# A graph network kernel: kept one-hots per item in the first stage, node stages in groups of four columns, folded layernorms, two best by two maxima

## Chip, cores and metric
One core of one Trainium2 chip runs the whole program. The metric is device time in microseconds (us), the median of the runs of one kernel. Time that a profile shows is from one profiled execution.

## What is computed
N = 3125 nodes with 256 features, E = 50,000 edges sorted by target (dst). Four parts, each added to x:

```python
edge_index = stack([src, dst])
x = x + gcn(_layernorm(x))   # h = xl @ w; deg; sum over edges of h[src] * dis[src] * dis[dst]; two gates
x = x + ffn0(_layernorm(x))  # graph attention over 32,768 other edges -> 16 sums -> layernorm
                             # -> 4 scores -> top 2 of 4 experts, gelu MLP 256-512-256
x = x + gnn1(_layernorm(x))  # z = xl @ W.T; softmax over the edges of a target; sum alpha * z[src]
x = x + ffn1(_layernorm(x))  # layernorm again * gamma + beta -> 8 scores -> top 2 of 8 experts
```

The layernorm of the first line of each part has no scale; ffn1 applies a second one with gamma and beta to its result.

## The kernel before
Nodes lie on P = 125 partitions by J = 25 columns. Every stage is a block with a program of its own for each engine (SP queues transfers, POOL gathers, PE multiplies, DVE and ACT do the rest); each block ends with a barrier of all engines, and order within an engine is the order written. `Link` makes DVE wait for its own last instruction.

- `constants`, then `block_gcn` (L190 to L497), the first stage. Edges stand in T1 = 400 columns of Q1 = 125. DVE turns src and dst into high and low digits (node = 25 * high + low). `lo_one_hot` (L409) makes two one-hots of 26 for all edges. `hi_one_hot` (L413) makes a one-hot of 128 for 40 columns at a time: 10 times to count degrees (PE L336) and again 10 times in the main loop. A round of that loop compares a line of the high digits of src, broadcast to all partitions from DRAM in two buffers (SP L283, DVE L441), looks up h * dis in three bf16 parts (PE L350), takes the value out (L451, L458), splits it (L459 to L463), multiplies three payloads (L465) and adds up (PE L357). The end grows x (L493, L497).
- `block_gat_tables` (L555): `layernorm_stats` and `layernorm_apply` for 25 columns, then 50 transposes on PE, copies on ACT, and only then 50 products of 16 columns (L603). DVE copies the result at L615.
- `block_gat_edges`: the loop over other edges, then `top2_gates` (L529 to L552): it ranks each score against every other one.
- `block_experts`: `route` (L889) makes prefix sums by doubling (L902, L903), positions and gates; `invert` (L933) makes one-hots (L953 to L956), which PE multiplies (L1136) into the list of rows of each expert's tiles; then a loop over tiles (52, later 56) with `weights`, `turned` (L1219, transposed rows out of PSUM) and `finish` (L1226).
- `block_z`: `WindowTables` first finds items, i.e. pairs of 128 edges and a window of 125 targets (415 of them), from the degrees (`vector_items`), gathers src, dst and edge values of each item (POOL L1324 to L1326) and turns them (`vector_rows`, `tensor_rows`); beside it a layernorm, transposes and the product z (PE L1458).
- `block_windows`: gathers z rows of each item (POOL L1568) and adds them up by window.
- `block_router`: two layernorms of 25 columns, gamma and beta (L1788, L1789), transposes, 50 products of 8 columns (L1774), `top2_gates` with 8 scores, then `block_experts` with 8 experts.

Of the kernel before, what the change touches and what calls it, by code (L numbers as in the profile page):

```python
# [14 lines left out]
BF16 = mybir.dt.bfloat16  # L15
# [5 lines left out]
N = 3125  # L21
# [40 lines left out]
assert IP <= I4 * 128  # L62
XS = 4
# [6 lines left out]
BN = 6  # L70

# [79 lines left out]

def three_parts(v, link, parts, rest, value):
# [8 lines left out]
def constants(nc, c):  # L161

    with ExitStack() as ctx:
# [4 lines left out]
        chain = m.sem("const_chain")  # L168
        with nc.Block() as block:

            @block.gpsimd
            def _(pool):
                pool.iota(row_i[:], pattern=[[1, 128]], base=0, channel_multiplier=0).then_inc(iotas, 1)
# [16 lines left out]
def block_gcn(nc, c, io):  # L190

    with ExitStack() as ctx:
        m = Memory(nc, ctx, "gcn_")
        rows_i = m.sb("rows_i", [R1, 2, C1, Q1], I32)
        rows_f = m.sb("rows_f", [R1, 2, C1, Q1])
        rows_hi = m.sb("rows_hi", [R1, 2, C1, Q1])
        rows_lo = rows_f
        rows_hi_b = m.sb("rows_hi_b", [R1, C1, Q1], BF16)
        dst_hi2 = m.sb("dst_hi2", [Q1, T1, 2], BF16)
        lo2 = m.sb("lo2", [Q1, 2, T1, 2], BF16)  # L200
        lo_hot = m.sb("lo_hot", [Q1, 2, T1, J2], BF16)
        hi_line = m.sb("hi_line", [128, 2, GG * Q1], BF16)
        hi_hot_t = m.sb("hi_hot_t", [P, 2, GG * Q1 + 4], BF16)
        hi_hot = m.sb("hi_hot", [Q1, 2, GG, 128], BF16)
        found = m.sb("found", [Q1, GG, J])
        val = m.sb("val", [Q1, GG])
        val_rest = m.sb("val_rest", [Q1, GG])
        val_b = m.sb("val_b", [Q1, 3, GG, 2], BF16)
        payload = m.sb("payload", [Q1, 2, GG, 3, J2], BF16)
# [6 lines left out]
        prod = m.sb("prod", [P, 4, D])  # L216
# [6 lines left out]
        sums = m.sb("sums", [P, 3, J])  # L223
# [9 lines left out]
        gate1 = m.sb("gate1", [P, D])  # L233
        zeros = m.sb("zeros", [1, D])
# [3 lines left out]
        ps_deg = m.ps("ps_deg", [128, J2])  # L238
        ps_sum = m.ps("ps_sum", [128, 3 * J2])
        ps_gate = m.ps("ps_gate", [128, D + 8])  # L240

        x_in, edges_in, gcn_in, gate_in = (m.sem(n) for n in ("x_in", "edges_in", "gcn_in", "gate_in"))
        hi_ready, hi_out = m.sem("hi_ready"), m.sem("hi_out")
        line_in = [m.sem(f"line_in{i}") for i in range(2)]
        ids_ready, ids_turned = m.sem("ids_ready"), m.sem("ids_turned")
        var_ready, std_ready, shift_ready = m.sem("var_ready"), m.sem("std_ready"), m.sem("shift_ready")
        xl_ready, mean_sum, mean_row_ready = m.sem("xl_ready"), m.sem("mean_sum"), m.sem("mean_row_ready")
# [3 lines left out]
        hot_ready, hot_free = m.sem("hot_ready"), m.sem("hot_free")  # L251
        deg_summed = m.sem("deg_summed")
        hot_t_ready, looked_up, looked_free = m.sem("hot_t_ready"), m.sem("looked_up"), m.sem("looked_free")
        payload_ready, all_summed = m.sem("payload_ready"), m.sem("all_summed")
        spa_in, spa_ready = m.sem("spa_in"), m.sem("spa_ready")
        zeroed, table_out = m.sem("zeroed"), m.sem("table_out")
        chain = m.sem("gcn_chain")
        half = GG // 2
        with nc.Block() as block:

            @block.sync
            def _(sp):
                sp.dma_start(rows_i[:, 0, :, :], io["src"].rearrange("(c r q) -> r c q", r=R1, q=Q1)).then_inc(edges_in, 16)
                sp.dma_start(rows_i[:, 1, :, :], io["dst"].rearrange("(c r q) -> r c q", r=R1, q=Q1)).then_inc(edges_in, 16)
                for part in PARTS:
                    sp.dma_start(c.x[part], io["x"].rearrange("(p j) d -> p j d", j=J)[part]).then_inc(x_in, 16)
# [1619 lines left out]
```

## Time and profile before
| what | value |
|---|---|
| median of 3 runs | 1903.91 us (1899.88 to 1905.93) |
| the profiled execution: its own time | 1895.71 us |
| its span, first to last instruction | 1893.9 us |
| PE busy | 1225.8 us (65%) |
| DVE busy | 1344.2 us (71%) |
| POOL busy | 910.1 us (48%) |
| ACT busy | 317.7 us (17%) |
| mean granted TensorE clock | 0.797 |

Each stage has a different engine that sets its pace, so the busy shares of the span say little; the timeline of each stage has to be read. "Idle before" behind a row is the time for which the engine stood still before it, and what released it. A clock of 1.00 is 2.4 GHz, 0.50 is 1.2 GHz.

### The profile page before, as it was taken

Reading aid. Unit: us, or ns where it says so; the run is one execution under the profiler, and the core shown is the slowest. Engines: PE = TensorE matmul, PEld = TensorE weight load, DVE = VectorE, ACT = ScalarE, POOL = GpSimd, SP = SyncE. Lnnn points to the kernel's source line nnn. Section 1 sums busy time; section 2 is a strip of 40 time slices with the busy share of each in tenths; the row PEclk is TensorE's granted clock in tenths of the full one; section 3 lists DMA queues with packets and bytes.
Section 4 is the critical chain, followed back from the end, with each engine's and each line's share of the span. In section 5 each row is a group of like instructions: output and inputs, shape, how many; then the busy total and the mean of one; then the engine's idle time right before and its main releaser. Section 6 shows DMA issues by size and latency. Waiting matters only on the chain. (4 is left out here: it accounts for less than half of the span.)

```text
span 1893.9 us, 28774 instructions
## 1 busy us (share of the span) xinstructions
PE 1225.8 (65%) x8026; PEld 893.1 (47%) x8027; DVE 1344.2 (71%) x2897; ACT 317.7 (17%) x738; POOL 910.1 (48%) x913
## 2 busy tenths in 40 slices
PE   1555255888888289994443767666666505499991
PEld 0455243444443178994333333334434305399991
DVE  6899837999998667775746888766666794644444
ACT  1100100000000034441210111111111001144440
POOL 0000027777774056662247777777777400155550
PEclk9666556999999689997675998877777655699996
DMA  5041022111113034446369543333444252022227
GB/s 141 21 144 63 29 68 38 31 34 35 34 31 111 12 95 135 135 131 171 114 200 361 130 107 107 107 106 107 107 107 107 62 206 68 23 70 71 70 66 214
DMA packets 80332, 187.93 MB, mean 99 GB/s; under 512 B 21204, under 2 KB 39503, under 8 KB 78310
## 3 DMA queue, kind: packets, MB, share of 16 engines
q0 software_dynamic: 38960, 86.81, 17.9%
q1 hardware_dynamic: 41290, 100.27, 17.0%
q14 instruction: 61, 0.50, 0.1%
q8 instruction: 21, 0.34, 0.1%
HBM read 156.06 MB, written 31.36 MB: 99 GB/s over the span
## 5 line engine op out<-in xcount | busy, mean ns | idle before, releaser
L1568 POOL DMA_INDIRECT windows_ring<-z_table,tables_src_i x415 | 397.2, 957 | 163.8 <-issue 123.2
L1592 PE MATMUL windows_part<-windows_ring,windows_prob 128*125 128x257 f32 x830 | 317.4, 517 | 155.2 <-DVE windows_acc L1685 138.2
L1592 PEld LDWEIGHTS windows_part<-windows_ring,windows_prob 128*125 128x125 f32 x830 | 181.2, 246 | 291.2 <-issue 268.7
L708 POOL DMA_INDIRECT gat_edges_ring<-h_table,gat_edges_src_i x256 | 250.2, 977 | 88.2 <-issue 77.7
L750 PE MATMUL gat_edges_ps_sum<-gat_edges_payload,gat_edges_hi_hot 128*125 128x500 f32 x512 | 240.3, 626 | 58.9 <-DVE gat_edges_payload L829 58.8
L1115 POOL DMA_INDIRECT L_ffn_xs<-x_rows,L_ffn_from_i x108 | 120.8, 1119 | 244.8 <-DVE L_ffn_to_i L968 212.5
L1153 PEld LDWEIGHTS L_ffn_ps_h<-L_ffn_xs_t,L_ffn_w_now 128*128 128x128 f32 x1728 | 210.6, 194 | 17.2 <-issue 6.8
L1153 PE MATMUL L_ffn_ps_h<-L_ffn_xs_t,L_ffn_w_now 128*128 128x128 f32 x1728 | 215.4, 278 | 4.6 <-DVE L_ffn_xs_t L1219 4.5
L1163 PE MATMUL L_ffn_ps_y<-L_ffn_w_all,L_ffn_hidden_s 128*128 x864 | 204.0, 379 | 0.0
L1126 POOL DMA_INDIRECT y_rows<-L_ffn_y,L_ffn_to_i x108 | 126.6, 1172 | 146.1 <-DVE L_ffn_y L1226 146.1
L1685 DVE TENSOR_TENSOR windows_acc<-windows_part,windows_acc 125x257 f32 x415 | 176.8, 426 | 21.7 <-issue 5.8
L750 PEld LDWEIGHTS gat_edges_ps_sum<-gat_edges_payload,gat_edges_hi_hot 128*125 128x125 f32 x512 | 99.9, 200 | 178.9 <-issue 115.5
L1672 DVE TENSOR_SCALAR windows_prob<-windows_node_row,tables_dst,windows_ex 128x125 f32<-128x125 f32 x415 | 165.2, 399 | 0.8 <-ACT windows_ex L1605 0.3
L1163 PEld LDWEIGHTS L_ffn_ps_y<-L_ffn_w_all,L_ffn_hidden_s 128*128 128x128 f32 x864 | 155.9, 190 | 16.8
L1194 ACT ACTIVATE L_ffn_hidden_s<-L_ffn_ps_h,L_ffn_w_now 128x128 f32<-128x128 f32 x432 | 123.5, 368 | 235.7 <-PE L_ffn_ps_h L1153 235.7
L829 DVE TENSOR_TENSOR gat_edges_payload<-gat_edges_lo_hot,gat_edges_beside 128x4000 f32<-128x4000 f32 (+1 forms) x32 | 138.0, 4314 | 0.0
L1226 DVE TENSOR_TENSOR L_ffn_y<-L_ffn_ps_y,L_ffn_b_all 128x256 f32<-128x256 f32 x108 | 45.9, 425 | 114.9 <-PE L_ffn_ps_y L1163 114.8
L588 POOL PARTITION_ALL_REDUCE most<-most_of x1 | 0.4, 389 | 246.6 <-DVEq L622 246.6
L1215 DVE COPY L_ffn_w_now<-L_ffn_w_all 128x1028 f32 x108 | 75.4, 699 | 38.2 <-issue 33.8
L1605 ACT ACTIVATE windows_ex<-windows_below 128x6 f32<-128x6 f32 x70 | 14.5, 207 | 469.9 <-DVE windows_below L1669 469.9
L1665 DVE TENSOR_TENSOR windows_logit<-windows_ring,windows_ad 128x6 f32<-128x6 f32 x70 | 11.6, 166 | 96.6 <-DMA windows_ring<-z_table,tables_src_i 72.4
L1194 ACT ACT_TABLE_LOAD x54 | 69.3, 1283 | 49.8 <-PE L_ffn_ps_y L1163 44.0
(425 smaller groups left out, 1500.0 us busy)
## 6 DMA issues: line engine op xcount, KB each, us to landing
windows_dst_line<-dst_line_dram SPq DMA_DIRECT2D x24, 576.0 KB, 6.8
gcn_hi_line<-hi_line_dram SPq DMA_DIRECT2D x10, 1250.0 KB, 6.2
L_ffn_attr<-in_edge_attr_dram SPq DMA_DIRECT2D x50, 250.0 KB
L_ffn_w_all<-in_L_ffn_W_dram SPq DMA_DIRECT2D x24, 512.0 KB
gat_edges_hi_line<-hi_line_dram SPq DMA_DIRECT2D x32, 250.0 KB
windows_ring<-z_table,tables_src_i POOLq DMA_INDIRECT x415, 2.8
L_ffn_y_back<-y_rows SPq DMA_DIRECT2D x10, 560.0 KB
gat_edges_ring<-h_table,gat_edges_src_i POOLq DMA_INDIRECT x256
```

The costliest lines, as they stand in the source:

```text
L708: pool.indirect_dma_start(ring[:, slot, u, :], None, c.h_table, at).then_inc(gathered[slot], 16)
L750: ins = pe.matmul(ps_sum[:, 0:J * HF], hi_hot[:, s, g, :], payload[:, s, g, :], start=False, stop=False, skip_group_check=True)
L829: v.tensor_tensor(payload[:, s, :, :].rearrange("q g (j f) -> q g j f", f=HF), spread(lo_hot[:, some(i * G2, G2), :], 3, [Q2, G2, J, HF]), ...
L1115: pool.indirect_dma_start(xs[:, t % XS, :], None, c.x_rows, bass.IndirectOffsetOnAxis(ap=from_i[:, t:t + 1], axis=0)).then_inc(xs_in[t % X ...
L1126: pool.indirect_dma_start(c.y_rows, bass.IndirectOffsetOnAxis(ap=to_i[:, t:t + 1], axis=0), y[:, t % YB, :], None).then_inc(y_out[t % YB], 16)
L1153: ins = pe.matmul(ps_h[s][:, h * 128:(h + 1) * 128], w1_now[:, s, k * hc * 128 + h * 128:k * hc * 128 + (h + 1) * 128], xs_t[:, s, k, :], ...
L1163: ins = pe.matmul(ps_y[s][:, 0:D], hidden[:, s, h, :], w2[:, bass.ds(e, 1), h, :].squeeze(1), start=(h == 0), stop=(h == hc - 1))
L1194: ins = act.activation(hidden[:, s, h, :], ps_h[s][:, h * 128:(h + 1) * 128], ACT.Gelu, bias=w1_now[:, s, up_w + h:up_w + h + 1])
L1568: pool.indirect_dma_start(ring[:, s, u, :], None, c.z_table, at).then_inc(gathered[s], 16)
L1592: ins = pe.matmul(part[bank][:, 0:D + 1], prob[:, half, u, :], ring[:, s, u, 0:D + 1], start=True, stop=True)
L1672: v.tensor_scalar(prob[:, half, u, :], node_row[:], tab.dst[:, some(g * UW + u, 1)], ex[:, half, u:u + 1], ALU.is_equal, ALU.mult).then_in ...
L1685: v.tensor_tensor(row, part[(s * UW + u) % PART][:, 0:D + 1], row, ALU.add).then_inc(part_free, 1)
```

## The change
Item list first. The number of whole groups of 128 edges ahead of each window is now found in `block_gcn` from the last dst of each group (loaded in `constants`, with x and the padded copies of src and dst), and not in `block_z` from the degrees. POOL gathers src and dst of each item there (8 gathers); `block_z` gathers only the edge values (4). The first stage then works on 416 items of 128 edges: since an item lies in one window, dst minus the window's base is below 125, and **one** one-hot of 128 per item (`hot`, 26 blocks of 16 items) is made once and kept. It serves the degrees (a product with a column of ones) and the sums (a product with the three bf16 parts of the value); the payloads and the low one-hot of dst are gone. What PE sums per item is brought to nodes by `to_nodes`, twice: 4 transposes, then 20 products of 25 columns in f32. Lines are 2048 long instead of 5000. xl is made again on ACT at the end, since its memory holds one-hots in between.

Node stages: `NodeNorm` does statistics (with bn_aggr), root, reciprocal and scaling for 4 columns at a time, 7 groups; `turn_group`, `copy_group` and `product(g - 1)` follow group by group in `block_gat_tables` and `block_router`. In the router the second layernorm is folded into the first (variance scaled by 1 + eps, plus eps squared), and gamma and beta are applied while the transposed rows are copied (ACT here, `turned` in the expert loop). `top2_gates` takes a maximum, masks it, takes the next. `route` uses a scan for prefix sums; `invert` works in two halves; the expert of each tile is found while PE multiplies.

```diff
 def block_gcn(nc, c, io):
...
+                for i in range(BI):
+                    v.tensor_tensor(halves(hot[:, span(i), :]), by_two(dst2[:, span(i), :], GI, 128), row_two(GI, 128),
+                                    ALU.is_equal).then_inc(hot_ready, 1)
...
+                def to_nodes(n):
+                    pe.wait_ge(per_item_ready, n)
+                    for k in range(I4):
+                        ins = pe.transpose(looked[0][:, k * 128:(k + 1) * 128], per_item[:, k * 128:(k + 1) * 128], c.ident[:])
+                    ins.then_inc(item_rows_turned, 1)
+                    pe.wait_ge(item_rows_ready, n)
+                    for k in range(I4):
+                        for a in range(P // J):
+                            ins = pe.matmul(looked[1][0:P, 0:J], w_hot[:, k, 4 - a:4 - a + P], item_rows[:, k, a * J:(a + 1) * J],
+                                            start=(k == 0 and a == 0), stop=(k == I4 - 1 and a == P // J - 1))
...
+                def look(i):
+                    pe.wait_ge(hot_t_ready, i + 1)
+                    if i >= 4:
+                        pe.wait_ge(looked_free, i - 3)
+                    for g in range(GI):
+                        for part in range(3):
+                            ins = pe.matmul(looked[i % 4][:, g * J:(g + 1) * J], hi_hot_t[:, i % 2, g * QW:(g + 1) * QW],
+                                            hd_b[:, part, :], start=(part == 0), stop=(part == 2))
...
+                    for g in range(i * GI, (i + 1) * GI):
+                        at = (g % BANK) * 3
+                        ins = pe.matmul(parts[g // BANK][:, at:at + 3], hot[:, g, :], val_b[:, g, :], start=True, stop=True)
...
+                for i in range(BI):
+                    if i + 1 < BI and i:
+                        compare(i + 1)
+                    find(i)
+                    if i + 1 in SPLITS:
+                        split(SPLITS.index(i + 1) - 1)
...
 def block_gat_tables(nc, c, io):
...
+                turn_group(pe, c, ps_turn, norm.xl_ready, turn_free, turned, 0)
+                pe.wait_ge(w_in, 48)
+                for g in range(1, len(NODE_GROUPS)):
+                    turn_group(pe, c, ps_turn, norm.xl_ready, turn_free, turned, g)
+                    product(g - 1)
+                product(len(NODE_GROUPS) - 1).then_inc(h_summed, 1)
...
+                norm.begin(v, link, c.x, 0)
+                for g in range(len(NODE_GROUPS)):
+                    if g + 1 < len(NODE_GROUPS):
+                        norm.begin(v, link, c.x, g + 1)
+                    norm.end(v, link, c.xl, c.x, g)
...
+class NodeNorm:
...
+    def begin(self, v, link, x, g):
+        j0, j1 = NODE_GROUPS[g]
+        for j in range(j0, j1):
+            v.bn_stats(self.st[:, j, :], x[:, j, :]).then_inc(link.sem, 1)
...
+        for j in range(j0, j1):
+            v.bn_aggr(self.mv[:, j, :], self.st[:, j, :]).then_inc(link.sem, 1)
...
+        v.tensor_scalar(self.var[:, j0:j1], self.mv[:, j0:j1, 1], self.scale, self.bias, ALU.mult, ALU.add).then_inc(self.var_ready, 1)
...
+def top2_gates(v, link, c, s, m2, exp_ready, exp_done):
...
+    def pick(i, score, t):
+        link(v.tensor_reduce(t, score, AX_X, ALU.max))
+        if i:
+            v.tensor_tensor(m2.gap[:], t, top[:, 0, :], ALU.subtract).then_inc(exp_ready, 1)
+        link(v.tensor_tensor(key[:], score, wide(t), ALU.is_equal))
+        link(v.tensor_tensor(key[:], key[:], spread(m2.order[:], 1, [P, J, e]), ALU.mult))
+        link(v.tensor_reduce(best[:], key[:], AX_X, ALU.max))
+        link(v.tensor_tensor(picks[i], key[:], wide(best[:]), ALU.is_equal))
...
+def route(v, link, c, experts, scratch, count_ready, counted, ps_cnt):
...
+    link(v.tensor_tensor_scan(flat(run[:]), flat(reset[:]), flat(chosen), 0.0, ALU.mult, ALU.add))
+    link(v.tensor_tensor(run[:], run[:], chosen, ALU.subtract))
...
+    for i in range(2):
+        link(v.tensor_tensor(used[:], run[:], c.pick[:, i, 0:e, :], ALU.mult))
+        link(v.tensor_reduce(slot[:, i, :], used.rearrange("p e j -> p j e"), AX_X, ALU.add))
...
+    for i in range(2):
+        of = slice(i * J, (i + 1) * J)
+        link(v.tensor_tensor(halves(hot_t[:, of, :]), by_two(slot_t2[:, of, :], tiles), row_two(tiles), ALU.is_equal))
+        v.tensor_scalar(hot_v[:, of, 0, :], hot_t[:, of, :], c.col[0:P, :], None, ALU.mult)
+        v.tensor_tensor(halves(hot_v[:, of, 1, :]), halves(hot_t[:, of, :]), by_two(pair_2[:, of, :], tiles), ALU.mult)
+        v.tensor_tensor(hot_r[:, of, :, :], by_two(slot_r2[:, of, :], 128), row_two(128), ALU.is_equal).then_inc(hots_ready, 1)
+    meanwhile()
     v.wait_ge(turned_back, 1)
...
+                    if wts.scaled is None:
+                        ins = v.tensor_copy(xs_t[:, s, :, :].rearrange("p k n -> p (k n)"), ps_x[s][:, 0:K * 128])
+                    else:
+                        for k in range(K):
+                            ins = v.tensor_scalar(xs_t[:, s, k, :], ps_x[s][:, k * 128:(k + 1) * 128],
+                                                  wts.scaled[:, 0, k:k + 1], wts.scaled[:, 1, k:k + 1], ALU.mult, ALU.add)
...
-                tab.vector_items(v, link, c)
...
-                tab.vector_rows(v, link, c)
+                tab.vector(v, link, c)
```

## Rows read from the trace of the kernel before
**Rows 1.** busy time by stage: us, then PE, PEld, DVE, ACT, POOL, clock, DMA
```profile
11.00:214.00 203.00, 91.64 (x2078) 79.27 (x2078) 180.44 (x280) 16.48 (x34) 2.14 (x6) 0.69 0.29 86
```

**Rows 2.** groups of instructions of the first stage: busy us, mean ns, idle before
```profile
L413 DVE TENSOR_TENSOR gcn_hi_hot<-gcn_dst_hi,row_b 125x5120 bf16<-125x5120 bf16 x20 | 55.6, 2819 | 0.0
L350 PE MATMUL gcn_looked<-gcn_hd_b,gcn_hi_hot_t 125*128 125x25 bf16 x1200 | 33.3, 180 | 4.0 <-DVE gcn_hi_hot_t L441 4.0
L441 DVE TENSOR_SCALAR gcn_hi_hot_t<-gcn_hi_line,col 125x5000 bf16<-125x5000 bf16 x10 | 15.1, 1519 | 0.0
L451 DVE TENSOR_TENSOR gcn_found<-gcn_looked,gcn_lo_hot 125x500 f32<-125x500 f32 x20 | 12.6, 672 | 0.0
L458 DVE TENSOR_REDUCE gcn_val<-gcn_found 125x40 f32<-125x1000 f32 x10 | 12.0, 1195 | 0.3
L409 DVE TENSOR_TENSOR gcn_lo_hot<-gcn_lo,row_b 125x10400 bf16<-125x10400 bf16 x2 | 11.2, 5576 | 0.0
```

**Rows 3.** timeline of DVE in the first stage: start us, length us
```profile
30.90 8.26 DVE L123 BATCH_NORM_STATS2 gcn_st<-x_nodes 125x6 f32<-125x256 f32 x25
...
104.37 1.52 DVE L441 TENSOR_SCALAR gcn_hi_hot_t<-gcn_hi_line,col 125x5000 bf16<-125x5000 bf16 x1
114.18 1.52 DVE L441 TENSOR_SCALAR gcn_hi_hot_t<-gcn_hi_line,col 125x5000 bf16<-125x5000 bf16 x1
...
206.01 6.82 DVE L497 TENSOR_TENSOR x_nodes<-x_nodes,xl_gcn 125x6400 f32<-125x6400 f32 x1
```

**Rows 4.** landing of one line transfer (L283), and compares behind the window stage's lines
```profile
DMA to landing us min/median/max: 5.7/6.0/8.0
...
993.01 0.82 DVE L1636 TENSOR_SCALAR windows_dst_hot_t<-windows_dst_line,col 125x2304 bf16<-125x2304 bf16 x1 [1.17 <-DMA windows_dst_line<-dst_line_dram]
995.01 0.82 DVE L1636 TENSOR_SCALAR windows_dst_hot_t<-windows_dst_line,col 125x2304 bf16<-125x2304 bf16 x1 [0.97 <-DMA windows_dst_line<-dst_line_dram]
```

**Rows 5.** TensorE alone by stretch: us, busy, granted clock; then timeline of both
```profile
232.00:234.00 2.00, 1.72 (x15) 0.98 0.61 205
246.00:256.00 10.00, 10.00 (x50) 0.50 0.00 0
...
236.93 19.38 PE L603 MATMUL gat_tables_ps_h<-gat_tables_w_gat,block_gat_tables_xt 128*125 128x16 f32 x100 [0.35 <-ACT block_gat_tables_xt L522]
...
256.41 0.57 DVE L615 COPY h_nodes<-gat_tables_ps_h 125x400 f32<-125x400 f32 x1 [23.62 <-issue]
...
1567.57 5.94 PE L510 MATMUL router_ps_turn<-ident,xl_windows 125*128 125x125 f32 x25 [1.07 <-DVE xl_windows L1789]
```

**Rows 6.** timeline of DVE from the router stage to the inverted lists
```profile
1518.04 3.04 DVE L123 BATCH_NORM_STATS2 router_st<-x_nodes 125x6 f32<-125x256 f32 x9 [1.52 <-PEq L107]
...
1593.55 0.37 DVE L1792 TENSOR_TENSOR router_score<-router_ps_r,router_br 125x200 f32<-125x200 f32 x1 [22.44 <-PE router_ps_r L1774]
...
1609.06 0.29 DVE L896 TENSOR_SCALAR L_ffn_triangle<-row,col 125x125 f32<-125x125 f32 x1 [1.20 <-PEq L107]
...
1623.12 0.19 DVE L940 TENSOR_SCALAR L_ffn_slot_t<-L_ffn_slot 125x50 f32<-125x50 f32 x1
...
1636.18 0.28 DVE L960 COPY L_ffn_inv<-L_ffn_ps_inv 128x112 f32<-128x112 f32 x1 [4.05 <-PE L_ffn_ps_inv L1136]
```

**Rows 7.** the same, second stage and its routing
```profile
633.84 0.57 DVE L537 TENSOR_TENSOR gat_edges_gate_big<-gat_edges_score 125x400 f32<-125x400 f32 x1
...
641.49 0.29 DVE L896 TENSOR_SCALAR L_ffn_triangle<-row,col 125x125 f32<-125x125 f32 x1 [1.34 <-PEq L107]
...
651.56 0.19 DVE L940 TENSOR_SCALAR L_ffn_slot_t<-L_ffn_slot 125x50 f32<-125x50 f32 x1
```

**Rows 8.** timeline of block_z
```profile
917.71 8.26 DVE L123 BATCH_NORM_STATS2 z_st<-x_nodes 125x6 f32<-125x256 f32 x25
...
942.01 22.06 PE L1458 MATMUL z_ps_z<-z_wt,block_z_xt 128*125 128x259 f32 x100
```

**Rows 9.** timeline of one tile of the last expert stage
```profile
1702.92 0.42 DVE L1226 TENSOR_TENSOR L_ffn_y<-L_ffn_ps_y,L_ffn_b_all 128x256 f32<-128x256 f32 x1 [1.41 <-PE L_ffn_ps_y L1163]
```

More of the change, by code:

```diff
@@ L62 @@
 assert IP <= I4 * 128
+GI = 16
+LAG = 8
+BI = -(-ITEMS // GI)
+IG = GI * BI
+BANK = 512 // 3
+SPLITS = (0, 6, 12, 18, 24, 26)
+SPLIT_OF = [sum(i >= n for n in SPLITS[1:]) for i in range(BI)]
+LP = -(-TW // 4)
+LAST = (LP - 2, LP - 1, E1 - (LP - 1) * 4 * QW)
 XS = 4
@@ L70 @@
 BN = 6
+NODE_GROUPS = tuple((j, min(j + 4, J)) for j in range(0, J, 4))
 class Link:
@@ new lines, in _ @@
+                for i in range(BI):
+                    if i + 1 < BI and i:
[3 more added lines that the diff above has]
+                        split(SPLITS.index(i + 1) - 1)
+                v.wait_ge(added, 1)
+                for n in range(3):
+                    now = slice(n * BANK, min((n + 1) * BANK, IG))
+                    ins = v.tensor_reduce(per_item[:, now], parts[n][:, 0:(now.stop - now.start) * 3].rearrange("d (g i) -> d g i", i=3),
+                                          AX_X, ALU.add)
@@ L720, in _ @@
                 act.wait_ge(s_["gate_in"], 1)
-                act.activation(exp_out[:], exp_in[:], ACT.Exp).then_inc(s_["gate_out"], 1)
+                act.activation(two.ratio[:], two.gap[:], ACT.Exp).then_inc(s_["gate_out"], 1)
             @block.tensor
@@ L1759, in _ @@
             def _(act):
-                for i in range(2):
-                    act.wait_ge(var_ready, i + 1)
-                    act.activation(std[:, i, :], small[:, 2, :], ACT.Sqrt).then_inc(std_ready, 1)
-                copy_turned(act, c, ps_turn, turn_free, turned)
+                norm.root(act, 0)
+                act.wait_ge(affine_turned, 1)
+                act.copy(c.wts.scaled.rearrange("p i k -> p (i k)"), ps_affine[:, 0:2 * K]).then_inc(scaled_ready, 1)
+                act.wait_ge(scaled_ready, 1)
@@ L1764, in _ @@
+                for g in range(len(NODE_GROUPS)):
+                    if g + 1 < len(NODE_GROUPS):
+                        norm.root(act, g + 1)
+                    copy_group(act, c, ps_turn, turn_free, turned, g, c.wts.scaled)
                 act.wait_ge(gate_in, 1)
-                act.activation(exp_out[:], exp_in[:], ACT.Exp).then_inc(gate_out, 1)
+                act.activation(two.ratio[:], two.gap[:], ACT.Exp).then_inc(gate_out, 1)
             @block.tensor
             def _(pe):
-                transpose_nodes(pe, c, ps_turn, xl_ready, turn_free, turned)
@@ new lines, in _ @@
+                pe.wait_ge(affine_in, 32)
+                pe.transpose(ps_affine[:, 0:2 * K], affine[:], c.ident[0:2 * K, 0:2 * K]).then_inc(affine_turned, 1)
+                turn_group(pe, c, ps_turn, norm.xl_ready, turn_free, turned, 0)
+                pe.wait_ge(w_in, 32)
+                for g in range(1, len(NODE_GROUPS)):
+                    turn_group(pe, c, ps_turn, norm.xl_ready, turn_free, turned, g)
+                    product(g - 1)
+                product(len(NODE_GROUPS) - 1).then_inc(summed, 1)
```

811 lines of the change are left out of this document (397 added, 414 removed).

## The prediction
> **What bounds the kernel now.** I read the busy times by stage, then the timeline of each stage that the change touches, looking for what ends the last wait. The first stage ends with the addition that is over at 212.8 us [rows 3]; its DVE is busy for 180.4 of 203 us while PE has 91.6 [rows 1]. So **DVE sets the first stage**, by instructions that can be added up [rows 2]. One round of its main loop lasts 9.81 us (104.37 to 114.18) for 40 columns [rows 3]. The two stages that turn nodes are bound by a **chain of whole steps**: DVE, then PE. In `block_gat_tables` DVE stands still for 23.6 us until the products are there (256.41), and PE needs 19.38 us for those products alone [rows 5]; in the router the same idle is 22.4 us, before 1593.55 [rows 6]. Routing is a chain of small linked DVE instructions, 1593.55 to 1636.18 and, with half the scores, 633.84 to 653 [rows 6, 7]. The loops over other edges, tiles and windows are not touched, but for `turned` in the last one; there DVE idles 1.41 us in each tile for PE [rows 9], so I cost that edit (two instructions for one, an estimated 0.15 us more) at nothing. If the idle were gone, it would cost 56 * 0.15 = 8 us.
>
> **Unit prices.** From L458 (1000 elements, 1.195 us) and L497 (6400, 6.82) an f32 instruction costs 0.15 + 0.00104 per element; from L413 and L409 a bf16 one-hot 0.15 + 0.00052 per element; L441 gives 0.15 + 0.00027 for a bf16 compare [rows 2, 3]. A linked instruction adds about 0.04, an unlinked one hides 0.08 (estimates). PE: a lookup takes 33.3/1200 = 0.028 us [rows 2]; an f32 pass at clock 0.50 is 19.38/100 = 0.194, and a product has two; a transpose is 5.94/25 = 0.24 [rows 5].
>
> **First stage, in the order of its end.**
> 1. x: it was queued behind two index transfers in the block; now it is queued in `constants`, once POOL has filled a tile, at an estimated 8.8 us. A line of 1.28 MB lands 6.0 us after its issue, and the window stage's lines of 0.59 MB follow each other by 2.00 us [rows 4]: 0.295 MB/us and a fixed 1.7. So 3.2 MB land at 8.8 + 1.7 + 10.8 = 21.3. The item list (about 22 small instructions, some 6 us) is done before. Statistics begin at 21.5 instead of 30.90 [rows 3].
> 2. Statistics up to the shift: 10.6, as now. 32.1.
> 3. Casts and digits of the gathered rows, 6.0. The 8 gathers run beside 1 and 2: POOL, which first waits for three small table writes of its own and for the padded copies, then issues them one per 1.25 us or so (an estimate), 10 us from some 16 to 22 on. If they are late, this waits for them, and with it everything of DVE behind it; I cost that at nothing, at most 5. 38.1.
> 4. `hot`: 26 blocks of 2048 elements, 0.15 + 1.07 - 0.08 = 1.14 each, 29.7. It replaces 20 one-hots of 5120, 55.6 us [rows 2]. 67.8.
> 5. Casts 1.7, h 10.3 (unchanged), copies 0.8, the low one-hot of 10,816 elements 5.8, a copy 0.7. 87.1.
> 6. `to_nodes(1)`, a **new wait**: 40 f32 passes of 25 columns. At 0.194 that is 7.8; at the full clock 3.9. DVE, h * dis and all lookups queue behind it. I take 7.8, as PE has been idle and the clock follows activity. Then 2.6 of small instructions. 97.5.
> 7. Look-up loop, 26 blocks. DVE: compare 0.68, product from PSUM 0.60, reduce 0.61, and 1.45 for each of 5 splits, 2.13 on average. PE: 48 lookups and 16 sums, 64 * 0.028 = 1.8. Lines: two buffers, so a line is asked for when the compare two blocks back is done; 0.52 MB land after 1.7 + 1.8 = 3.5, with compare and semaphores 4.45 for two blocks, **2.2 per block**. The three are close; the lines are just last: 57.2, and 1.4 ahead and 1.1 behind. 157.2. The bounds are 1.9 per block (everything hidden) and 3.4 (a short line lands as late as a long one).
> 8. Reduces 1.8, transposes 1.2, copy 0.7, `to_nodes(2)` 7.8, sums and root 1.1. 169.8. ACT makes xl meanwhile (25 instructions, an estimated 12.4 us), ready at the same time.
> 9. Growing x: 10.0 + 7.5 + 0.4 = 17.9. End at 187.7 instead of 212.8: **25.1 us less**.
>
> **gat_tables.** First transposable group after two `begin` and one `end`: 5.9 us. A group then costs DVE 3.8, but PE 8 * 0.24 + 16 * 0.194 = 5.0. PE is the bound: 25 columns * (2 * 0.24 + 4 * 0.194) = 31.5. Together 37.6, and the copy at L615 stood 42.4 behind the stage's start (212.83 + 1.2 to 256.41) [rows 3, 5]: **4.7 less**. bn_aggr has no row; between 0.1 and 0.4 us it hides under PE, but for the first 8.
>
> **Router.** The stage starts at 1518.04 and its scores begin at 1593.55, 75.5 us [rows 6]. The second layernorm and both gamma and beta passes go. Again 5.9 + 31.2 = 37.1: **38.4 less**. SP's queue has the 9 MB of expert weights ahead of the rows that POOL fetches later. By 0.295 MB/us the two take 12.2/0.295 = 41 us; the first fetch stood some 120 us behind the stage's start and now stands some 65 behind it, so they stay hidden, with 20 us to spare.
>
> **Choice, routing, lists.** With 8 scores ten instructions have 200 or fewer elements (0.37, strided 0.58) instead of five of 1600 (1.82): 7.3 for the 14.3 of [rows 6], 7.0 less; routing takes 5.2 for the 14.06 between 1609.06 and 1623.12, 8.8 less; the halves cost DVE 0.4 more, but half of PE's 4.05 is hidden, and the tile's expert fits into the rest, 1.2 less. With 4 scores [rows 7]: 1.8, 10.07 - 4.1 = 6.0 and 1.6. **26.4 less**. The scan has no row; one element per 1.04 ns is 0.36 for 200, and I allow for twice that. The Trainium skill's "DVE: opcode table, instruction layouts, handler registers and perf-mode slots", section 6, says that the scan runs at half throughput; no trace here shows it, and the sum would be 0.3 us longer in all.
>
> **block_z.** Without the item list the statistics, now at 917.71, wait only for the weights, at about 914.7; 3.0 earlier. Of three sets of transposes ahead of z, one is left. The product, now from 942.01 [rows 8], starts at 937.9: **4.1 less**. The three gathers per item block were hidden; the edge gathers stay so.
>
> **Sum.** 25.1 + 4.7 + 38.4 + 26.4 + 4.1 = 98.7, less 0.3 for the scan's neighbours: 98.4. Against the profiled execution 1895.7 - 98.4 = 1797.3. The median of the runs is 8.2 above that execution, so I forecast **1805.5**, with 1795 to 1815 for this case alone.
>
> **Rivals.**
> - *The clock rises in the group loops.* PE is busy without a gap there. For it: transposes alone brought the clock to 0.98 [rows 5]. Against it: in 246 to 256 PE was wholly busy with products of 16 columns at 0.50 [rows 5]. If it rose, DVE would bound both stages (about 27.5), 10 less in each, and `to_nodes` 8 less: 1777. The Trainium skill, "TensorE: Matmul & The Clock Gate", section "Why this matters for your kernels", has it that a TensorE kept busy gets to its full clock; by it this case would be the forecast, but the trace disagrees for narrow products (0.50 at full busy). 14%.
> - *Lines land late.* If 0.52 MB take 6.0 us like 1.28 MB, a block costs (6.0 + 0.8)/2 = 3.4, 88 us for 57: 1836. For it: the wait of 1.17 for a short line [rows 4]; against it: 4 of those in flight follow each other by 2.0. 18%.
> - *The groups don't overlap* (the change doesn't do what it says): DVE 24 and PE 31 one behind the other in both stages, 20 more in each: 1845. 4%.
> - *Slower than before:* the gain is 98 us over 26 blocks, 3.8 per block. Were a block to cost over 6.0, a line landing after more than 11.2 us, all is lost. At two lines that wait for each other, 12.0 us, the block is 6.4: 109 more, 1914. The slowest line took 8.0 [rows 4]. 2%.
>
> **How the numbers follow.** Forecast 60%, clock 14%, late lines 18%, no overlap 4%, slower 2%; 2% for something else, faster. About 0.3% is what a measurement of this kernel can tell from no change. Faster 0.97, same 0.01, slower 0.02. The range leaves out no overlap, slower and the edges of the outer two: 1776 to 1836; the bounds of the unknown costs (block 1.9 to 3.4, `to_nodes` 3.9 to 7.8) lie in it.
>
> **What would show it.** Right: growth of x ends near 188 us; 26 compares 2.2 apart; DVE idle some 7 us ahead of `deg`; in both node stages PE without gaps at 0.50, scores 37 us behind the start; z's product 27 us into its block. Wrong: a clock of 1.00 there, compares behind lines by over 1 us, or a wait for the gathers at the digits; or a change in the pace of the window loop, which the sum takes as it was.

## The result and the profile after

The median fell from 1904.53 to 1817.19 us (4 runs each; 1899.88 to 1905.93 against 1814.43 to 1818.5). The ratio is 0.954, interval 0.952 to 0.956: 87.3 us less where 98.4 were forecast. 1817.2 lies in the range of 1776 to 1836, above the 1795 to 1815 that the forecast gave for its own case. The profiled execution of the changed kernel took 1818.5 us with a span of 1816.7.

Cut at the same instructions in both traces, the span divides like this (us; the sum of the gains is the difference of the spans, 77.2):

| stretch | before | after | gain | forecast |
|---|---|---|---|---|
| first stage, to the end of x's growth | 212.83 | 202.94 | 9.9 | 25.1 |
| `gat_tables`, to the copy of the products | 43.58 | 39.74 | 3.8 | 4.7 |
| choice with 4 scores | 7.65 | 6.03 | 1.6 | 1.8 |
| routing and lists with 4 | 23.48 | 16.53 | 7.0 | 7.6 |
| `block_z`, to its product | 31.25 | 26.75 | 4.5 | 4.1 |
| router, to its scores | 75.51 | 38.36 | 37.2 | 38.4 |
| choice with 8 scores | 15.51 | 8.07 | 7.4 | 7.0 |
| routing and lists with 8 | 27.12 | 18.17 | 9.0 | 10.0 |
| the touched ones together | | | 80.3 | 98.7 |
| other edges, experts, windows, last experts | | | -3.1 | 0 |

The touched stretches fall 18 us short, and 15.2 of these are in the first stage. Its timeline on DVE with the issue of x on SP, and behind it the transfers of its lines (what ends the idle time before a row stands in square brackets):

```profile
3.29 0.75 SPq L252 DMA_DIRECT2D x_nodes<-in_x_dram  x2
...
21.64 1.73 DVE L128 BATCH_NORM_STATS2 gcn_st<-x_nodes 125x6 f32<-125x256 f32 x5 [2.68 <-DMA x_nodes<-in_x_dram]
...
36.03 0.43 DVE L561 CAST gcn_src_rows<-gcn_rows_i 128x512 f32<-128x512 int32 x1 [2.07 <-DMA gcn_rows_i<-src_pad,tables_item_t_i]
...
97.54 0.18 DVE L611 TENSOR_SCALAR gcn_deg<-gcn_looked 125x25 f32<-125x25 f32 x1 [7.64 <-PE gcn_looked L489]
...
155.49 0.75 DVE L603 TENSOR_SCALAR gcn_hi_hot_t<-gcn_hi_line,col 125x2048 bf16<-125x2048 bf16 x1 [1.46 <-DMA gcn_hi_line<-hi_line_dram]
...
157.36 0.75 DVE L603 TENSOR_SCALAR gcn_hi_hot_t<-gcn_hi_line,col 125x2048 bf16<-125x2048 bf16 x1
...
160.07 0.75 DVE L603 TENSOR_SCALAR gcn_hi_hot_t<-gcn_hi_line,col 125x2048 bf16<-125x2048 bf16 x1 [0.87 <-DMA gcn_hi_line<-hi_line_dram]
...
162.84 0.75 DVE L603 TENSOR_SCALAR gcn_hi_hot_t<-gcn_hi_line,col 125x2048 bf16<-125x2048 bf16 x1 [0.93 <-DMA gcn_hi_line<-hi_line_dram]
...
172.12 1.59 DVE L643 TENSOR_REDUCE gcn_per_item<-gcn_parts 128x170 f32<-128x510 f32 x3 [1.43 <-PE gcn_parts L509]
...
184.36 0.18 DVE L651 TENSOR_TENSOR gcn_sums<-gcn_looked,gcn_hd 125x25 f32<-125x25 f32 x1 [8.69 <-PE gcn_looked L489]
...
201.45 1.49 DVE L660 TENSOR_TENSOR x_nodes<-x_nodes,gcn_grown 125x1280 f32<-125x1280 f32 x1
```

```profile
L603 DVE TENSOR_SCALAR gcn_hi_hot_t<-gcn_hi_line,col x26: 744/753/755, 88.8 to 166.0; 125x2048 bf16<-125x2048 bf16 x26
its engine sat idle before it (us, times) until:
  DMA gcn_hi_line<-hi_line_dram: 15.1, 16
...
DMA to landing us min/median/max: 3.4/4.7/5.0
```

Statistics begin at 21.64 instead of 30.90 [rows 3], 0.1 from the forecast. The wait of 2.07 us at 36.03 is the gathers: they come late. The wait of 7.64 before `deg` is the new one of `to_nodes(1)`, forecast at 7.8. Then the loop: in 16 of the 26 blocks DVE stands in front of a line ahead of its compare (L603), for 0.6 to 1.5 us, 15.1 us in all, and a line lands 4.7 us after its issue. From the first hd parts (99.9) to the reduces (172.12) the loop takes 72.2 us; 59.7 were forecast.

The costliest groups of DVE in this stage, as in [rows 2] (busy us, mean ns, idle before):

```profile
L577 DVE TENSOR_TENSOR gcn_hot<-gcn_dst,row_b 128x2048 bf16<-128x2048 bf16 x26 | 29.6, 1219 | 0.0
...
L603 DVE TENSOR_SCALAR gcn_hi_hot_t<-gcn_hi_line,col 125x2048 bf16<-125x2048 bf16 x26 | 19.5, 751 | 15.7 <-DMA gcn_hi_line<-hi_line_dram 15.1 <-PE gcn_looked L501 0.5
L621 DVE TENSOR_TENSOR gcn_found<-gcn_looked,gcn_lo_hot 128x400 f32<-128x400 f32 x26 | 14.8, 568 | 2.1 <-PE gcn_looked L501 2.1
L624 DVE TENSOR_REDUCE tables_edge<-gcn_found 128x16 f32<-128x400 f32 x26 | 14.8, 570 | 0.9
```

The one-hots of 20 halves, 55.6 us [rows 2], have become the 29.6 of L577, as forecast. So the work is what the sum had; what it lacks is mainly time that DVE stands in front of a line.

The two grouped node stages, TensorE alone by stretch (us, busy, granted clock, DMA share, GB/s), then the DVE instructions that end them, those of the lists, and the start of z's product (914.00; `block_z` starts at 887.25):

```profile
215.00:240.00 25.00, 25.00 (x125) 0.50 0.33 115
1504.00:1528.00 24.00, 24.00 (x119) 0.50 1.07 386
```

```profile
204.37 1.41 DVE L172 BATCH_NORM_STATS2 gat_tables_norm_st<-x_nodes 125x6 f32<-125x256 f32 x4
...
242.68 0.57 DVE L804 COPY h_nodes<-gat_tables_ps_h 125x400 f32<-125x400 f32 x1 [11.30 <-PE gat_tables_ps_h L782]
...
914.00 11.21 PE L1555 MATMUL z_ps_z<-z_wt,block_z_xt 128*125 128x259 f32 x50
...
1492.09 1.08 DVE L172 BATCH_NORM_STATS2 router_norm_st<-x_nodes 125x6 f32<-125x256 f32 x3 [1.21 <-PEq L112]
...
1530.45 0.37 DVE L1892 TENSOR_TENSOR router_score<-router_ps_r,router_br 125x200 f32<-125x200 f32 x1 [11.18 <-PE router_ps_r L1869]
...
1538.52 0.29 DVE L1072 TENSOR_SCALAR L_ffn_triangle<-row,col 125x125 f32<-125x125 f32 x1 [1.20 <-PEq L112]
...
1543.90 0.19 DVE L1109 TENSOR_SCALAR L_ffn_slot_t<-L_ffn_slot 125x50 f32<-125x50 f32 x1
...
1556.69 0.28 DVE L1131 COPY L_ffn_inv<-L_ffn_ps_inv 128x112 f32<-128x112 f32 x1 [1.35 <-PE L_ffn_ps_inv L1309]
```

The stages are bound as the sum had it: PE works 25 and 24 us without a gap at a clock of 0.50, the lower of its two levels, and the wait of DVE for the products has shrunk from 23.6 and 22.4 us [rows 5, 6] to 11.3 and 11.2. Scores stand 38.4 us behind the router's start; the forecast said 37.1.

### The profile page after: what moved, and what is told of

The parts are those of the page before. It is cut to its first block and busy times, and to the rows that moved or that the text cites. A ratio compares the mean times of both kernels' runs of the same rounds, so it can differ in the third digit from the quotient of the medians.

```text
span 1816.7 us, 29009 instructions
## 1 busy us (share of the span) xinstructions
PE 1238.9 (68%) x8183; PEld 906.8 (50%) x8184; DVE 1270.8 (70%) x2900; ACT 336.4 (19%) x775; POOL 912.3 (50%) x914
## 3 DMA queue, kind: packets, MB, share of 16 engines
q1 hardware_dynamic: 42756, 100.68, 17.9%
## 5 line engine op out<-in xcount | busy, mean ns | idle before, releaser
L1761 DVE TENSOR_TENSOR windows_logit<-windows_ring,windows_ad 128x6 f32<-128x6 f32 x70 | 11.7, 167 | 101.8 <-DMA windows_ring<-z_table,tables_src_i 77.3
```

## The experiments

All times beside runs of the kernel before on the same chip, whose medians there were 1900.8, 1902.6 and 1901.8 us. "First stage" is the end of x's growth, 202.94 above. Experiments 4, 6, 7 and 10 leave that stage as it is; it ends at 198.5 to 202.5 there, so one trace against another differs by up to 4.5 us in it. In experiments 1, 3 and 5 some small tiles were moved to make room for the lines. A time without a range is that of one run.

**1 to 3. What sets the pace of the look-up loop.** The first run has four line buffers:

```diff
-                    if i >= 2:
-                        sp.wait_ge(hot_t_ready, i - 1)
-                    sp.dma_start(hi_line[:, i % 2, :], ...).then_inc(line_in[i % 2], 16)
+                    if i >= 4:
+                        sp.wait_ge(hot_t_ready, i - 3)
+                    sp.dma_start(hi_line[:, i % 4, :], ...).then_inc(line_in[i % 4], 16)
```

> Four line buffers in the look-up loop of the first stage instead of two (some small tiles moved to make room); a line is asked for four blocks ahead. In the changed kernel the loop takes 72.2 us (99.9 to 172.1) where 59.7 were forecast, and a line lands 4.7 us after its issue. Theory A, a line's landing at two lines in flight sets the pace, (4.7 + 0.75)/2 = 2.72 us a block: with four in flight the pace falls to what DVE needs, 2.1 to 2.3, the loop to 59 to 62 us, and the time by 10 to 13 us. Rival B, the lines share a limited rate (0.52 MB in 2.7 us): a line then lands after some 10 us, and loop and time stay. Rival C, DVE and PE set the pace by waiting for each other: loop and time stay, and compares wait for PE.

Measured: 1809.0 us (1807.5 to 1811.7), ratio 0.951 (0.950 to 0.953). First stage 188.53. No compare waits for a line any more; the reduces behind the loop start at 157.71. Timeline of DVE in its loop (compare, product, reduce, compare):

```profile
114.65 0.75 DVE L601 TENSOR_SCALAR gcn_hi_hot_t<-gcn_hi_line,col 125x2048 bf16<-125x2048 bf16 x1
115.32 0.57 DVE L619 TENSOR_TENSOR gcn_found<-gcn_looked,gcn_lo_hot 128x400 f32<-128x400 f32 x1
115.92 0.57 DVE L622 TENSOR_REDUCE tables_edge<-gcn_found 128x16 f32<-128x400 f32 x1
116.53 0.75 DVE L601 TENSOR_SCALAR gcn_hi_hot_t<-gcn_hi_line,col 125x2048 bf16<-125x2048 bf16 x1
...
157.71 1.59 DVE L641 TENSOR_REDUCE gcn_per_item<-gcn_parts 128x170 f32<-128x510 f32 x3 [1.43 <-PE gcn_parts L507]
```

Blocks without a split are 1.88 us apart, all of it DVE at work. Lines still land in 4.4 us (median), although one is now asked for every 2.2 us or so instead of every 2.7: they were not at a limit of rate (rival B), and DVE and PE don't hold each other up (rival C). The first stage gains 14.4 us against the first trace of the changed kernel and 10 to 14 against the others with the same first stage. The median is only 8.2 below the changed kernel's; in the trace of this run the window stretch, which the edit doesn't touch, is 5.2 longer (555.5 for 550.3), of which more below.

The second run fetches two lines in all:

```diff
-                for i in range(BI):
-                    if i >= 2:
-                        sp.wait_ge(hot_t_ready, i - 1)
+                for i in range(2):
                     sp.dma_start(hi_line[:, i % 2, :], ...)
...
-                    v.wait_ge(line_in[i % 2], 16 * (i // 2 + 1))
+                    v.wait_ge(line_in[i % 2], 16)
```

> Only the first two lines are fetched and every block compares against one of them, so the look-ups use wrong codes from the third block on; this prices the loop without its line traffic. Theory A: 2.1 to 2.3 us a block, loop 57 to 62 us, like four buffers or up to 2 us less. Rival C: the pace stays at 2.7.

Measured: 1804.4 us, first stage 188.53, to the hundredth the same as with four buffers. It entered the loop 1.2 us later (x came later) and ran it in 55.6 us from the first find to the reduces, against 56.8: four buffers are within 1.2 us of (almost) no line traffic, and 55.6 over 26 blocks is 2.14 a block, the 2.13 of DVE in the forecast. The changed kernel takes 70.6 us for it, and 65.7 to 70.4 in the four other traces with this first stage.

The third has one transfer per two blocks:

```diff
-            hi_line = e.sb("hi_line", [128, 2, GI * QW], BF16)
+            hi_line = e.sb("hi_line", [128, 2, 2 * GI * QW], BF16)
...
-                for i in range(BI):
+                for i in range(BI // 2):
                     if i >= 2:
-                        sp.wait_ge(hot_t_ready, i - 1)
+                        sp.wait_ge(hot_t_ready, 2 * (i - 1))
```

> One transfer per two blocks (1.05 MB), two such buffers; the same room as four lines, half the transfers. It tells the fixed part of a landing from its size. If the fixed part dominates, 1.05 MB land after 6 to 7 us and a block costs about (6.5 + 2.9)/4 = 2.35 us: 8 to 10 us less. If a landing is proportional to size, 9.4 us: (9.4 + 2.9)/4 = 3.1 us a block, 9 us more.

Measured: 1808.6 us, first stage 193.43, 9.5 us less than in the changed kernel. Twice the bytes land 0.4 us later than one line (5.1 for 4.7; other traces have 4.2 to 4.5 for the one line):

```profile
  DMA gcn_hi_line<-hi_line_dram: 6.3, 4
...
DMA to landing us min/median/max: 4.3/5.1/7.7
```

Only four compares still wait, 6.3 us in all, some of them behind a straggler of up to 7.7 us.

**4. Fold or overlap.** TensorE waits for the whole layernorm in both node stages:

```diff
 def turn_group(pe, c, ps, xl_ready, ps_free, turned, g):
-    pe.wait_ge(xl_ready, j1)
+    pe.wait_ge(xl_ready, J)
```

(The same helper serves the router; ScalarE takes all roots first.)

> In both grouped node stages TensorE waits for the whole layernorm before the first transpose; the folded layernorm stays. It splits the gain of the router (37.2 us in the trace) into fold and overlap. By the sum: VectorE 22 to 24 us, then TensorE 31.5, 54 to 58 us for 38.4 in each stage, 16 to 20 more in each, 1849 to 1857 in all; of the router's gain then 17 to 20 are the overlap and the rest the fold. Rival: the transposes in one burst bring TensorE's clock up as in the kernel before and its part shrinks; then 45 to 50 per stage.

Measured: 1842.2 us. The stages take 51.4 and 50.3 us for 39.7 and 38.4, 11.7 and 11.9 more, so the rival in this expectation came closest. After 16 transposes in one piece the clock rose; among the groups' products it fell again, although TensorE was busy without a gap:

```profile
228.00:232.00 4.00, 4.00 (x36) 0.87 0.98 358
232.00:234.00 2.00, 2.00 (x14) 0.61 0.98 358
...
236.00:252.00 16.00, 16.00 (x79) 0.50 0.01 3
```

TensorE's part is 28.0 us (225.5 to 253.5) where the sum had 31.5. Of the router's 37.2 us, 11.9 are therefore the overlap and 25.3 the rest, which is above all the second layernorm with its gamma and beta passes; no run takes that rest apart.

**5. Three mends together**: three line buffers, the sums over nodes in bf16, and the gathers not behind the third small write.

```diff
-        item_rows = m.sb("item_rows", [128, I4, 128])
+        item_rows = m.sb("item_rows", [128, 3, I4, 128], BF16)
...
-                            ins = pe.matmul(looked[1][0:P, 0:J], w_hot[:, k, 4 - a:4 - a + P], item_rows[:, k, a * J:(a + 1) * J],
+                            for part in range(2 * n - 1):
+                                ins = pe.matmul(looked[1][0:P, 0:J], w_hot[:, k, 4 - a:4 - a + P],
+                                                item_rows[:, part, k, a * J:(a + 1) * J],
...
-                pool.dma_start(c.x_rows[0:1, :], zeros[:]).then_inc(table_out, 16)
-                pool.wait_ge(table_out, 48)
+                pool.wait_ge(table_out, 32)
```

> Three mends of the first stage on top of the changed kernel: three line buffers (a landing of 4.4 to 4.7 us and a compare of 0.75 over three is 1.8 us, below VectorE's 2.13 a block), the two small table writes that the gathers need are waited for without the third (the row of zeros goes behind the gathers), and the sums over nodes in bf16: one pass of exact counts the first time, three bf16 parts the second. Loop: 14 us less, as with four buffers. Gathers: the wait of 1.3 to 2.9 us before the cast of the src rows goes if the writes land before the third; if all three were held up by x's transfer, nothing. First sum over nodes: 40 passes of 25 columns at the 0.028 us of a look-up are 1.1 us for 8.6, 6.5 less. Second: 120 passes 3.4 us for 8.7, and 1.9 us more of VectorE for the parts: 3.4 less. Sum 14 + 1.5 + 6.5 + 3.4 = 25 less in the first stage than the changed kernel; growth of x ends at 177 to 179 instead of 202.9. If an f32 pass is slow for its stationary side and bf16 gains nothing there, 187.

Measured: 1799.6 us (1797.8 to 1803.1), ratio 0.945 (0.943 to 0.948), the fastest version: 17.6 us under the changed kernel's median. First stage 183.75, 19.2 less and not 25. The loop gives 12.4 of the 14 us (58.2 for 70.6 from the first find to the reduces), the first sum the 6.3 of 6.5:

```profile
90.31 0.18 DVE L614 TENSOR_SCALAR gcn_deg<-gcn_looked 125x25 f32<-125x25 f32 x1 [1.35 <-PE gcn_looked L491]
...
152.51 1.59 DVE L646 TENSOR_REDUCE gcn_per_item<-gcn_parts 128x170 f32<-128x510 f32 x3 [1.43 <-PE gcn_parts L512]
...
165.17 0.18 DVE L655 TENSOR_TENSOR gcn_sums<-gcn_looked,gcn_hd 125x25 f32<-125x25 f32 x1 [6.73 <-PE gcn_looked L491]
```

`deg` waits 1.35 us for 7.64; from the copy of the item rows to `deg` it is 3.1 us for 9.4. Two parts of the expectation failed. The second sum gains nothing (9.8 us from copy to sums, 9.4 before): it has 20 products in three parts, 60 passes and not the 120 of the expectation, and they take 6.58 us, 0.110 each and not the look-ups' 0.028 to 0.030; the splitting costs DVE the rest. The first sum was misjudged in the same two ways: 20 passes in 2.31 us, where the expectation had 40 in 1.1. An f32 product there has two passes of 0.215 each. And the gathers are as late as ever, since the two writes that they do need land late too:

```profile
13.90 0.49 POOL L405 DMA_DIRECT2D dst_pad<-gcn_last_i  x1
22.69 1.09 POOL L413 DMA_INDIRECT gcn_rows_i<-dst_pad,tables_item_t_i  x1 [8.30 <-DMA dst_pad<-gcn_last_i]
...
src_pad<-gcn_last_i POOLq DMA_DIRECT2D x1, 0.2 KB, 8.3
dst_pad<-gcn_last_i POOLq DMA_DIRECT2D x1, 0.2 KB, 8.5
x_rows<-gcn_zeros POOLq DMA_DIRECT2D x1, 1.0 KB, 2.5
```

(The last three rows: bytes, and us from issue to landing.)

A write of 0.2 KB issued at 13.90 lets POOL go on only at 22.69, 1.8 us after x has landed (20.89). x's 3.2 MB are under way then. The write to `x_rows`, which this run issues at 32.8, long after x, lands after 2.5 us; in the changed kernel the same write, issued at 15.2, lets POOL go on only at 23.9. That x's transfer holds such a write up is the reading that fits both; a run with x behind the small writes was not made. The Trainium skill says under "DMA: Bandwidth & Descriptors", section "Issuing engines are not separate DMA queues", that transfers of all issuing engines end up on the same 16 DMA engines and interleave there; the 8.3 us for 0.2 KB here, against 2.5 for 1 KB without x, agree.

**6. The copy of a turned tile in the last expert stage.**

```diff
-                    if wts.scaled is None:
+                    if True:
                         ins = v.tensor_copy(xs_t[:, s, :, :]...)
```

> The last expert stage copies a turned tile in one instruction (0.42 us) as before, and leaves gamma and beta out of its values; the changed kernel has two of 0.40. The forecast costed this edit at nothing; 56 * 0.31 = 17 us would be all of it on the path. If it is hidden, the stretch from the lists to the end stays at 259.6 to 262.7 us, the spread of five executions; if it is what makes this stretch longer than the 257.7 of the profiled execution before, it falls to 257 to 258.

Measured: 1819.2 us; the last expert stretch is 260.1 us, the changed kernel's 260.0, and the other traces of the family have 258.1 to 262.7. The 17 us of a second instruction on the path are excluded: it is hidden, as costed, to within that spread.

**7. A burst ahead of the groups.**

```diff
+                for _ in range(28):
+                    pe.transpose(ps_turn[1][:, 0:128], c.ident[:], c.ident[:])
                 turn_group(pe, c, ps_turn, norm.xl_ready, turn_free, turned, 0)
```

> 28 extra transposes of the identity in front of each grouped node stage, on TensorE's idle time, so that it enters the groups with a burst behind it. Theory A: the clock rises in the burst and falls again once products of 16 and 8 columns are in the mix, as in the run with one part after the other (27.8 us for TensorE's part instead of 31.5): 1 to 4 us less in each stage, 2 to 8 in all. Rival, the clock case of the forecast: once up it stays at 1.00, VectorE sets the pace and each stage is 10 us shorter. If the burst does not raise it: nothing, or up to 1 us more.

Measured: 1819.1 us; the stages take 39.1 and 36.9 us, 0.6 and 1.5 less than in the changed kernel. Theory A in direction, at the small end of its range for one stage and under it for the other. The whole is no shorter than the changed kernel, since the window stretch, which nothing touched, is 5.9 us longer in this trace (556.2).

```profile
204.00:208.00 4.00, 1.53 (x13) 1.00 0.00 0
212.00:236.00 24.00, 24.00 (x119) 0.50 0.41 132
```

The burst brings the clock to 1.00. Behind it TensorE has little to do (busy for 1.53 of 4 us), and then it is at 0.50 for the 24 us in which it is wholly busy with the groups. Which of the two took the clock down, the idle time or the groups' products, this trace does not tell; in experiment 4 there was no idle time and it fell as well.

**8 and 10. How much the untouched stretches move.** Both kernels once more, each with a trace.

> The kernel before once more, with a trace, to see how much untouched stretches move between executions. The profiled execution before was 8.8 us under its median; its window stretch was 548.3 us and its last expert stretch 257.7, where six traces of the changed family show 548.3 to 555.5 and 259.6 to 262.7. If that was chance, this run shows a longer sum of the two, 808 to 815 instead of 806.0, and the total near 1901; if the change itself lengthens them, they come out at 806 again.

> The changed kernel once more, with a trace, for the spread of one execution against the next. First stage 198 to 203 us; window stretch anywhere in 547 to 556, expert stretches 243 to 247 and 259 to 263; grouped stages 39.7 and 38.4 as in every trace, within 0.1. If the window stretch of the changed kernel were longer by nature, it would lie above 550 again.

Measured: before 1908.5 us, changed 1816.4 us. The window stretch of the kernel before is 554.9 us this time (548.3 in the first trace), its last experts 259.7 (257.7), its first experts 248.2 (245.8). Over ten traces of the changed kernel and its variants the window stretch runs from 547.5 to 556.2. In the changed kernel the grouped stages, the choice and the lists repeat to within 0.02 us (39.74, 38.37, 8.07, 18.17); the first stage doesn't, 202.94 and 199.69: its lines landed in 4.7 us in the one and 4.4 in the other. In the kernel before these stretches move more: `gat_tables` 43.58 and 44.39, the lists with 8 scores 27.12 and 27.91. The window stretches of both kernels cover each other, so the longer windows of the first trace after are no effect of the change. The expert stretches are less clear with two traces before: the last ones take 258.1 to 262.7 us in the ten traces, the first ones 242.6 to 246.7, so an effect of a microsecond or two on either is not excluded.

**9. A line in halves.**

```diff
-                    sp.dma_start(hi_line[:, i % 2, :], ...).then_inc(line_in[i % 2], 16)
+                    for at in (slice(0, GI * QW // 2), slice(GI * QW // 2, GI * QW)):
+                        sp.dma_start(hi_line[:, i % 2, at], ...).then_inc(line_in[i % 2], 16)
```

> Each line of the look-up loop comes in two transfers of 0.26 MB, asked for together, into the same two buffers. It tells how a landing splits into a fixed part and a part by size. The forecast's split was 1.7 us and 3.4 us per MB; a half then lands after 2.6 us and a block costs at most what it did. By the runs so far (0.52 MB 4.4 to 4.7, 1.05 MB 5.1, 1.28 MB 6.2 us) it is about 3.7 and 1.3 to 2 per MB: a half lands after 4.0 to 4.4 us, and the loop stays within 3 us of 72 or grows a little by the second issue.

Measured: 1810.6 us, first stage 200.99, from the first find to the reduces 68.4 us (changed kernel: 65.7 to 70.6 in five traces). A half lands after 3.4 us (median), between the 2.6 of the forecast's split and the 4.0 to 4.4 of the expectation, which missed too. The loop stays: compares wait for lines for 12.5 us, 15.1 and 11.6 in the two traces of the changed kernel. A line now needs two transfers, issued one behind the other, and the compare waits for both.

```profile
DMA to landing us min/median/max: 2.9/3.4/4.7
```

## Why the prediction was off, point by point

**First stage, step 7, the look-up loop: the step that failed.** It had 2.2 us per block from a landing of 3.5 us; the block's structure was right (two buffers, a line asked for when the compare two blocks back is done), and its term for the landing was too small. With the measured 4.7 us a block is (4.7 + 0.75)/2 = 2.72, 26 of them 70.9 us, and the trace has 70.6 from the first find to the reduces. The other traces with this first stage follow the same rule: landings of 4.2, 4.4 and 4.5 us (twice) give 64.4, 67.0 and 68.3, and the loops take 65.7, 67.7, 69.6 and 70.4. From the first hd parts to the reduces it is 72.2 for 59.7, 12.5 us of the 15.2 by which the first stage fell short, and experiments 1 and 2 give it back: with four buffers the loop's end stands at 157.7, where the forecast had 157.2, and the stage's at 188.5, forecast 187.7.

The error lies in how I took a landing apart. A single line of 1.28 MB took 6.0 us, and lines of 0.59 MB followed each other by 2.00 [rows 4]; I read the second as a rate (0.295 MB/us) and what was left of the first as a fixed 1.7 us. But the spacing of transfers that overlap says only that the rate is at least so high, and nothing of a fixed part. The landing of the 0.59 MB lines themselves stood in the same profile and was not used:

```profile
windows_dst_line<-dst_line_dram SPq DMA_DIRECT2D x24, 576.0 KB, 6.8
...
986.00:1022.00 36.00, 12.54 (x356) 10.97 (x357) 20.26 (x59) 0.00 (x0) 28.09 (x26) 0.50 0.99 369
```

These lines took 6.8 us (median), longer than the 6.0 of a line of 1.28 MB, and the spacing of 2.00 is about what four buffers make of that: (6.8 + 0.82)/4 = 1.9. Yet 6.8 would have been no price for the look-up loop either, since (6.8 + 0.75)/2 is 3.8 a block: in the window stage the DMA engines are busy for 0.99 of the time, with the gathered rows of z beside the lines, and in the look-up loop for 0.58:

```profile
103.00:160.00 57.00, 36.72 (x1248) 34.92 (x1248) 41.10 (x78) 0.00 (x0) 0.00 (x0) 0.50 0.58 189
```

That this load is the reason for the longer landing fits, and no run here varies it alone.

In the look-up loops the landings by size are 0.26 MB 3.4, 0.52 MB 4.2 to 4.7, 1.05 MB 5.1, and 1.28 MB 6.0 us [rows 4] (medians). A straight line through them is about 3 us and 2.2 us per MB, an estimate. So the small line that I priced by the large one keeps most of its time. The Trainium skill, "DMA: Bandwidth & Descriptors", section "Anatomy of one DMA — SWDGE (gpsimd) path", has 2.0 us plus the bytes at 436 GB/s; an estimate by that is 3.2 us for 0.52 MB and 4.9 for 1.28. The measured landings, of transfers that SP issues, are 1.0 to 1.5 us longer, and they decide.

**Step 3, the gathers: mis-sized within its bound.** Costed at nothing, at most 5; they were 2.1 us late in the profiled execution (1.3 to 3.4 in the other traces of the family). POOL got to them at 23.9 us where 16 to 22 was assumed: it waited 8.2 us for a small write, which was there 2 us after x.

**Step 1, x: right by luck.** x was there at 21.64 (21.5), but it was asked for at 3.29 us, not at the assumed 8.8, and took some 18 us and not 12.5 (1.7 + 10.8). Two errors of over 5 us cancelled.

**Steps 6 and 8, `to_nodes`: mis-sized twice, by 0.8 us.** Its 40 passes took 8.60 us at a clock of 0.50, 0.215 each, where the forecast took 0.194 from products of 16 columns. The idle time of DVE ahead of `deg` is 7.64 us, since other work covers the first microsecond. With what stands around them the two steps were 0.7 and 0.6 us longer than forecast.

**The other steps of the first stage** came within 0.3 us: the statistics 10.6 (10.6), `hot` 29.6 (29.7), growth 17.6 (17.9).

**Rival "lines land late": right in kind, half its size.** It had 6.0 us for a line and 3.4 per block, 1836. The truth lies between it and the forecast, and so does the time, 1817.

**The grouped stages: right.** 0.9 and 1.3 us longer than the sum; PE is the bound at 0.50, and a group takes 4.9 us. The rival of a rising clock is ruled out by the rows at 215 to 240 and 1504 to 1528, and experiments 4 and 7 show that even once it has risen it does not hold. The rule of the Trainium skill that was weighed against it ("TensorE: Matmul & The Clock Gate", section "Why this matters for your kernels": a TensorE kept busy gets to its full clock) doesn't carry to these products of 16 and 8 columns: 25.00 us of 25.00 busy at 0.50. The price of "don't overlap" was wrong, though: 11.7 and 11.9 us per stage and not 20, since one part after the other gets a faster TensorE for its first groups, and DVE's part is 22.1 us and not 24.

**Choice, routing, lists, `block_z`: right to about 1 us.** Routing with 8 scores took 5.38 us (5.2), with 4 scores 4.22 (4.1); the lists gained 1.1 with 4 experts and 0.3 with 8, where 1.6 and 1.2 were forecast. The 9 MB of expert weights stayed hidden, as costed: the first copy of weights stands 2.9 us behind the lists in both traces (1556.69 to 1559.60; 1636.18 to 1639.09 before). Two prefix scans are in these, 0.57 us for 200 elements and 0.37 for 100:

```profile
1539.47 0.57 DVE L1077 TENSOR_TENSOR_SCAN L_ffn_run<-L_ffn_reset,chosen 125x200 f32<-125x200 f32 x1
```

A sum of two f32 operands over 200 elements is 0.37; a scan is 0.2 more. The trace agrees with the half throughput that the Trainium skill states ("DVE: opcode table, instruction layouts, handler registers and perf-mode slots", section 6): (0.57 - 0.15)/200 is 2.1 ns an element for 1.04.

**The offset of 8.2 us: an accident taken for a property.** The profiled execution before (1895.7) was shorter than any run beside it, and the trace of experiment 8 shows where: windows 6.7, first experts 2.4, last experts 2.0 us shorter than in the next one. By medians the gain is 87.3 us, by the touched stretches of the first pair of traces 80.3. The second pair (experiments 8 and 10) has 85.8 for the same stretches, as the first stage of the changed kernel is 3.3 us shorter there and the touched stretches before are 1.4 longer. So most of the 7 us between is what one trace differs from the next, in touched stretches too.

## What to carry to other kernels

The landing of a transfer is not its size over a rate, and not its size alone. Take it from a transfer of about the same size, look how busy the DMA engines are around it, and put a transfer under light load beside it as the other bound; the spacing of overlapped transfers holds no fixed part. Where a loop with two buffers waits for a load, its pace is (landing + use)/2, and a third buffer is worth the difference to the engine's own work, once for each block (7.5 to 12.4 us over 26 blocks here). And before carrying the offset of one profiled execution over to a median, trace the kernel twice: here untouched stretches of one kernel differed by 11 us.

## What was new about the hardware

- Landing of a line that is broadcast to 128 partitions, by size, in the look-up loops: 0.26 MB 3.4 us, 0.52 MB 4.2 to 4.7, 1.05 MB 5.1, 1.28 MB 6.0. Asked for every 2.2 us they land as fast (4.4) as every 2.7 (4.7). In the window stage, at a DMA share of 0.99, 0.59 MB took 6.8.
- A write of 0.2 KB issued on POOL while 3.2 MB asked for by SP were under way took 8.3 us; one of 1 KB issued after them took 2.5.
- TensorE wholly busy for 24 to 25 us with 8 f32 transposes and 8 narrow products (16 passes) in turn stays at a granted clock of 0.50. It reaches 1.00 in a burst of 28 transposes (4.7 us). After 16 transposes in a row it had 0.87 over 4 us, and it was back at 0.50 among the products, busy without a gap.
- A bf16 pass of 25 columns took 0.110 us in the sums over nodes (60 in 6.58 us), 0.028 to 0.030 in the look-ups; an f32 product of the first kind has two passes of 0.215.
